# First group of heads of each attention: scores by three accumulated matmuls over 32 rows instead of one over a stacked copy

**Profile.** The page is one execution under the profiler, slowest core; times in us unless marked ns, Lnnn a source line. Parts: engine busy times, 40 slices in busy tenths (PEclk is TensorE's granted clock), DMA queues, the critical chain, the costliest instruction groups (busy, mean ns, idle before and its releaser), DMA issues.

```text
span 291.3 us, 4344 instructions; the slowest of 8 cores (286.3 to 291.3 us)
## 1 busy us (share of the span) xinstructions
PE 258.2 (89%) x1528; PEld 201.0 (69%) x1528; DVE 203.1 (70%) x401; ACT 159.1 (55%) x349; POOL 107.7 (37%) x98
## 2 busy tenths in 40 slices
PE   0298998799999899988399989999996999999996
PEld 0276985666575667885277565766895999879795
DVE  2689567799987925868958898933889577644232
ACT  2290731877786953634558687964753446563320
POOL 0196391994101082194800591074026304060000
PEclk9999999599999999999969999999999999999999
DMA  6947799997930006929992904003006553200001
GB/s 112 331 173 252 190 163 200 286 282 213 158 65 0 3 1 185 172 60 215 154 211 91 136 8 146 0 2 137 8 2 214 218 198 136 104 0 0 2 0 72
DMA packets 12117, 35.69 MB, mean 123 GB/s; under 512 B 1472, under 2 KB 4800, under 8 KB 9408
## 3 DMA queue, kind: packets, MB, share of 16 engines
q1 hardware_dynamic: 12096, 35.42, 49.1%
HBM read 25.46 MB, written 0.52 MB: 89 GB/s over the span
## 4 chain that ended last, share of the span: by engine, by line
PE 65%; DVE 12%; DMA 10%; ACT 6%; SPq 3%; issue 2%; DVEq 0%; ACTq 0%
PE ps L860 10%; PE ps L935 10%; PE ps L908 9%; PE ps L846 8%; PE ps L1025 7%; PE ps L1036 6%; PE ps L898 4%; DMA staged<-in_weights 4%; DMA packed_q<-queries 4%; DVE w L716 3%; DMA xh<-in_x 2%; PE ps L1076 2%; PE ps L1088 2%; PE ps L1057 2%; ACT tile L464 2%
## 5 line engine op out<-in xcount | busy, mean ns | idle before, releaser
L284 POOL TENSOR_TENSOR w<-staged,w 128x512 fp32r<-128x512 f32 x50 | 72.4, 1476 | 75.5 <-ACT w L417 63.7
L663 DVE CUSTOM_DVE_ANT_0 tile<-tile,away 128x512 f32<-128x512 f32 x64 | 55.3, 866 | 0.0
L464 ACT ACTIVATE tile<-tile,least 128x512 f32<-128x512 f32 x64 | 46.2, 722 | 9.4 <-DVE least L663 9.4
L477 ACT ACTIVATE pT<-ps 128x512 f32<-128x512 f32 x64 | 37.8, 592 | 23.9 <-PE ps L908 23.9
L655 DVE SCALAR_TENSOR_TENSOR tile<-ps,mask 128x512 f32<-128x512 f32 x64 | 43.5, 682 | 10.4 <-PE ps L898 10.4
L908 PE MATMUL ps<-ident,tile 128*128 128x128 f32 x256 | 41.9, 290 | 4.2 <-ACT tile L464 4.1
L908 PEld LDWEIGHTS ps<-ident,tile 128*128 128x128 f32 x256 | 32.7, 149 | 14.3 <-ACT tile L464 6.8
L846 PE MATMUL ps<-enc,w 128*128 128x512 f32 x96 | 36.1, 459 | 0.8 <-DVE keys L613 0.8
L417 ACT ACTIVATE w<-staged 128x512 fp32r<-128x512 f32 x52 | 28.4, 620 | 13.9 <-DMA staged<-in_weights 10.2
L898 PE MATMUL ps<-packed_k,packed_q 96*128 96x512 f32 x64 | 29.6, 467 | 6.0 <-DMA packed_q<-queries 4.2
L935 PE MATMUL ps<-pT,values 128*32 128x256 f32 x256 | 30.7, 382 | 0.1
(11 more groups left out here) (84 smaller groups left out, 351.9 us busy)
## 6 DMA issues: line engine op xcount, KB each, us to landing
staged<-in_weights SPq DMA_DIRECT2D x20, 1024.0 KB, 8.1
packed_k<-keys SPq DMA_DIRECT2D x24, 256.0 KB, 7.9
packed_q<-queries SPq DMA_DIRECT2D x24, 128.0 KB, 7.6
staged<-in_enc SPq DMA_DIRECT2D x1, 1024.0 KB, 7.2
bias_out<-in_rows SPq DMA_DIRECT2D x3, 256.0 KB, 8.3
xr<-in_x SPq DMA_DIRECT2D x2, 256.0 KB, 3.5
xh<-in_x SPq DMA_DIRECT2D x2, 256.0 KB, 7.2
bias_v<-in_rows SPq DMA_DIRECT2D x2, 256.0 KB, 9.0
```

The lines of the kernel that those rows point to most:

```text
L284: pool.tensor_tensor(block_part(n, LO)[:, c], staged[:, n % STAGES, c], block_part(n, HI)[:, c].bitcast(F32), ALU.subtract).then_inc(w_lo[ ...
L464: act.activation(tile[:, u % TILES], tile[:, u % TILES], ACT.Exp, scale=-1.0, bias=least[:, u % TILES:u % TILES + 1], accum_out=rowsum[:, ...
L477: act.activation(pT[:, head % P_HEADS, :, t * P:(t + 1) * P], turn_bank(u).rearrange("p (k q) -> p k q", k=KT), ACT.Copy).then_inc(taken, 1)
L663: dve.tensor_tensor_reduce(out=tile[:, u % TILES], in0=tile[:, u % TILES], in1=away[:, t], scale=1.0, scalar=3.0e38, op0=ALU.add, op1=ALU.min,
```

**Old kernel.**

| | before |
|---|---|
| time, median of 3 | 294.11 us |
| profiled execution: span of its slowest core | 291.3 us |
| spans of the eight cores | 286.3 to 291.3 us |
| granted TensorE clock, by core | 0.976 to 0.988 |
| TensorE busy | 258.2 us (89%) |
| VectorE, ScalarE, GpSimd busy | 203.1, 159.1, 107.7 us |
| chain that ended last, by engine | PE 65%, DVE 12%, DMA 10%, ACT 6% |

**Computes.**

```python
def attention(q, k, v, mask):                       # 16 heads of 32
    scores = jnp.einsum('bhqd,bhkd->bhqk', q, k) / jnp.sqrt(jnp.float32(HD))
    scores = scores * mask - 10000.0 * (1.0 - mask)
    probs = jax.nn.softmax(scores, axis=-1)
    return jnp.einsum('bhqk,bhkd->bhqd', probs, v)
x = x + attention(q, k, v of layernorm(x)) @ w_ao + b_ao
x = x + attention(q of layernorm(x), k and v of ctx) @ w_co + b_co
x = x + gelu(layernorm(x) @ w1 + b1) @ w2 + b2
x = x + alpha * single_head_attention(x @ w_q.T, ctx @ w_k.T, ctx @ w_v.T) @ w_o.T
```

**Modification.** Group 0 of each attention is no longer stacked. Its scores are three accumulated matmuls that read the 32 rows of a head straight from `queries` and `keys`, in which group 0's heads now lie as four blocks of 32 rows (the host's reordering leaves out the first group). The packs of group 1 take the place of group 0's in the queue, so they are issued ahead of the load that they followed (self_out, w1_0). The first score waits for the queries instead of a pack, and a pack waits only for the scores of the group that was packed in its slot before.

```diff
+def packed_before(n):
+    earlier = [i for i in range(n) if i % GROUPS_IN == n % GROUPS_IN and i % G]
+    return earlier[-1] if earlier else None
+
+def packs_upto(n):
+    return sum(1 for i in range(n + 1) if i % GROUPS_IN == n % GROUPS_IN and i % G)
...
-                if n >= GROUPS_IN:
-                    sp.wait_ge(scores, GROUP * (n - GROUPS_IN + 1))
+                if packed_before(n) is not None:
+                    sp.wait_ge(scores, GROUP * (packed_before(n) + 1))
...
             load("cross_k")
-            pack(SELF, 0)
+            pack(SELF, 1)
             load("self_out")
-            pack(SELF, 1)
...
             load("last_v")
-            pack(CROSS, 0)
+            pack(CROSS, 1)
             load("w1_0")
-            pack(CROSS, 1)
             pack(CROSS, 2)
...
-                if i % GROUP == 0:
-                    pe.wait_ge(group_in[g % GROUPS_IN], 16 * 2 * len(PASSES) * (g // GROUPS_IN + 1))
+                if i == 0:
+                    pe.wait_ge(ready, ready_upto(FIRST[f"{attention_name(which)}_q"]))
+                elif i % GROUP == 0:
+                    pe.wait_ge(group_in[g % GROUPS_IN], 16 * 2 * len(PASSES) * packs_upto(g))
                 if u >= 2:
                     pe.wait_ge(masked, u - 1)
+                if i < GROUP:
+                    rows = slice(j * HD, (j + 1) * HD)
+                    for n, (q, k) in enumerate(PASSES):
+                        mm = pe.matmul(score_bank(u), queries[rows, 0, q, t * P:(t + 1) * P], keys[which][rows, 0, k, :],
+                                       start=(n == 0), stop=(n == len(PASSES) - 1))
+                    mm.then_inc(scores, 1)
+                    return
                 pe.matmul(score_bank(u), packed_q[:, g % GROUPS_IN, j, t * P:(t + 1) * P],
                           packed_k[:, g % GROUPS_IN, j], start=True, stop=True).then_inc(scores, 1)
...
-    by_feature = lambda x: x.reshape(*x.shape[:-1], G, GH, HD).swapaxes(-1, -2).reshape(x.shape)
+    def by_feature(x):
+        by_head = x.reshape(*x.shape[:-1], G, GH, HD)
+        turned = by_head.swapaxes(-1, -2).reshape(*x.shape[:-1], G, P)
+        straight = by_head.reshape(*x.shape[:-1], G, P)
+        return np.concatenate([straight[..., :1, :], turned[..., 1:, :]], axis=-2).reshape(x.shape)
```

**Estimate beforehand.** TensorE was taken to bound most of both attentions; 294.1 - 4.2 (cross) + 2.5 (self) = 292.4 us with the self attention's clock dip, about 288.5 without, so 291.2 us was forecast, range 287.5 to 295.0.

**After the run.** Run time went up by 2.1%.

| | before | after |
|---|---|---|
| time, median of 4 | 293.87 us (292.29 to 295.71) | 299.77 us (299.30 to 302.08) |
| ratio, with its 95% interval | | 1.0212 [1.0169, 1.0255] |
| profiled execution: span of its slowest core | 291.3 us (core 3) | 297.5 us (core 6) |
| spans of the eight cores | 286.3 to 291.3 us | 292.1 to 297.5 us |
| granted TensorE clock, by core | 0.976 to 0.988 | 0.954 to 0.970 |

The kernel is 5.9 us slower.

The account below looks back on a forecast made before the run.

Parts of the forecast that it names:

- the stall of 4.21 us for the packs of the second group vanishes: Cross attention: TensorE's 4.21 us wait at 145.08 us for group 1's packed queries should vanish, its packs being issued earlier.
- stall and dip together: Cross attention: 4.2 us from the vanished wait for packs plus 3.0 us from the low clock (0.62 for 8 us) behind it.
- without the stall the clock is 2.4 GHz throughout: Cross attention: the 8 us at granted clock 0.62 right behind the wait for packs would run at 2.4 GHz, worth 3.0 us.
- eight scores gain 3.8 us of matmuls at 0.235 us, of which VectorE's waits swallow 0.8 us: Cross attention: two more 512-column matmuls per score cost 3.8 us, some 0.8 us falling into VectorE waits; 3.0 us net loss.
- the self attention gains nothing at its start and loses 2 to 3 us: Self attention: start still waits for self_out's weights; added matmuls and later packs lose 2 to 3 us; a held clock returns 3.4.
- The strongest way to the other side: Clock dips in both attentions as before, 32-row matmuls cost over 0.235 us when alternating with full-height ones; time 296 us.
- The sum without the dip in the self attention: Whole kernel if added matmuls keep the clock up in the self attention's idle stretch: about 288.5 us, against 292.4 otherwise.

**Why the prediction was wrong.**

The prediction was 291.2 us, faster; the kernel took 299.77 us against 293.87, ratio 1.0212 [1.0169, 1.0255].

The main cause: the scores made by matmuls over 32 rows let TensorE's granted clock fall to 1.2 GHz in the cross attention, at about 133 to 137 us, and it came back only after about 148 to 154 us, with TensorE busy 8.00 of 8.00 us in that time. From the first score to the first context matmul (below, the stretch) the cross attention took 22.1 to 25.2 us a core instead of 16.8 to 19.9, on average 5.4 us more of the 6.3 us that the mean span grew by. With the same matmuls over all 128 rows, and nothing else changed, the clock stayed full in all eight cores, that stretch took 15.95 us and the kernel 292.5 us. That edit also takes away every change between 32 and 128 rows, which costs 0.2 us each time, so the runs do not say which of the two the clock answers to.

Step by step:

- That the stall of 4.21 us for the packs of the second group vanishes: right. No packed score waits for a DMA any more. But stall and dip together were forecast to give 7.2 us. With one full-height matmul a score in place of the packed one, so with no stall and no added work, the stretch took 15.05 us in the six cores that kept full clock: 3.1 us below the mean before (18.1) and 4.5 us below core 3's 19.5. In the stall's place came waits for VectorE, 0.98, 0.86 and 0.28 us in three steps.
- That without the stall the clock is 2.4 GHz throughout: this is the step that failed. It took idleness for the only thing that lowers the clock. The stall went and the low clock came anyway, earlier and for about 14 to 20 us instead of 3 to 7. In a run with all heads on the same 32 rows one core kept its clock: its span was 285.4 us and its stretch 16.05 us, the seven others had spans of 293.8 to 298.0 us and stretches of 23.6 to 25.2. So the failed step cost 7.5 to 9.1 us of the stretch in a core. The Trainium skill, in "TensorE: Matmul & The Clock Gate", section "What's actually happening", says that the rate is set by how busy the engine has lately been; read as the profile's busy time, this trace disagrees: 100% busy at a granted clock of 0.50, while the kernel with 128 rows had 7.48 of 8.00 us busy at 1.00.
- That eight scores gain 3.8 us of matmuls at 0.235 us, of which VectorE's waits swallow 0.8 us: mis-sized twice. The price of a matmul was right, since three more over 32 rows add 0.69 us when they follow others of that height. What the sum left out is the change of height: three over 32 rows and the two over 128 behind them take 1.56 us, five over 128 rows 1.15, so a pair of changes costs 0.4 us, and seven pairs make about 2.9 us more (an estimate from these rows). On the other hand the waits for VectorE swallow nearly all of it: against the 15.05 us above, the stretch at full clock was 16.05 us with 32-row scores and 15.95 us with the same matmuls over 128 rows. So the added work cost 1.0 us of the stretch where 3.0 was forecast, and at full clock the cross attention would have gained 2.0 us on average and 3.5 on core 3, not 4.2. In "TensorE: Matmul & The Clock Gate", section "Why this matters for your kernels", the Trainium skill puts a single matmul over 32 rows at the time of one over 128; the trace agrees for matmuls that follow one of their own height (0.23 us each).
- That the self attention gains nothing at its start and loses 2 to 3 us, unless the added matmuls keep the clock up: near in size, but not for the reason given. The stretch grew by 1.6 us on average (16.3 to 17.9 us), its clock was 1.00 in every core, and core 3's earlier dip of 0.57 was gone. With the same matmuls over 128 rows it was 16.3 us, so the added matmuls cost nothing there and the 1.6 us come with the low height. With the change in the self attention alone the kernel took 293.2 and 294.9 us beside 293.1 and 294.9 before. Some 1.4 us come back between the two attentions; that VectorE, further behind before, catches up there is argued only.
- The strongest way to the other side: matmuls over 32 rows that cost more when they alternate with full-height ones. That was named and is real, 0.2 us a change, but with it the prediction had only the old dips, and 296 us. It did not ask whether 32-row scores alone can bring a dip with no stall.
- The sum without the dip in the self attention is 292.4 - 3.4 = 289.0 us by the prediction's own terms, not 288.5; this changes nothing of the above.

A small gain exists once the clock holds. With the six full-height matmuls that ran ahead of the cross attention moved into its steps 1 to 3, four a step as in the self attention, the changed kernel took 291.98 us, ratio 0.9963 [0.9942, 0.9984] to the kernel before (292.82 us beside it). The kernel before with the same move was not run, so how much of these 0.4% the move gives by itself is not shown. With 16 full-height matmuls whose result nobody reads put between the 32-row scores (3.7 us of work more) it took 295.49 us, ratio 1.0079, still 1.3% below the plain change.

How the chip weighs matmuls over 32 rows, changes of height and turns (the transposes of the probabilities) against full-height matmuls stays open, as does why single cores escaped.

**What to carry to other kernels.**

Before a full-height matmul is replaced by matmuls over fewer rows, look at what stands between them. Each change between 32 and 128 rows cost 0.2 us here, so count these changes and not only the matmuls. Busy time in the profile does not tell whether the clock will hold, so read the granted clock of that stretch in every core. Try spreading full-height work over the steps with 32-row matmuls instead of running it ahead of them: that added no work here and was worth about 2.4% against the plain change (ratios to the kernel before of 0.9963 and 1.0212). And price a stall on several cores (2.8 to 5.3 us here) and against the next engine that would be waited for, not by its length on one core.

**What the hardware showed that was not expected.**

- TensorE 100% busy at a granted clock of 0.50 for 13 us on end (core 6, 137 to 150 us). In the profiled executions the low clock came in 15 of the 16 cores that ran scores over 32 rows with only two full-height 512-column matmuls after each of them in steps 1 to 3, and in none of the 16 of the two kernels with four.
- Matmuls of 512 columns at full clock cost 0.23 us each over 32 rows as over 128, but each change between the two heights cost 0.2 us more, and the load of the stationary operand then started only with its matmul. The profile counts that as busy time.
- The same program can go either way: core 7 of one run kept the full clock and went through the stretch in 16.05 us, the seven others lost it and took 23.6 to 25.2 us. In one execution of the changed kernel one core of eight kept it too (285.6 us against 294.5 to 300.3).
